# Gates and expert biases of a mixture layer through full 128x128 tiles, with three slots of its pipeline moved

**Profile.** How to read it: one execution, slowest core, us unless ns; L and a number is a source line. 1 busy time by engine, 2 the same in 40 slices (tenths; PEclk the granted TensorE clock), 3 DMA queues, 4 the chain that set the end, 5 groups by cost and what they waited for, 6 DMA issues and landing times. The chain is left out here.

```text
span 1752.2 us, 42254 instructions
## 1 busy us (share of the span) xinstructions
PE 1640.3 (94%) x14878; PEld 1216.3 (69%) x14925; DVE 1405.5 (80%) x4155; ACT 1218.3 (70%) x4793; POOL 737.1 (42%) x926
## 2 busy tenths in 40 slices
PE   8999999999899898789999999788888999999998
PEld 7886568999755565236668888556555677777777
DVE  6877887777889988998867888698899776777775
ACT  4557997666699998128984444386798766777775
POOL 2235881000266886017761111011677433444455
PEclk9999999999967999889999999989999999999999
DMA  9001000000000000000000000214000000111110
GB/s 296 1 1 39 2 2 1 2 1 2 2 2 2 2 2 1 1 1 2 2 1 2 2 2 2 93 48 192 1 1 2 1 1 13 49 49 50 51 36 26
DMA packets 16001, 43.28 MB, mean 25 GB/s; under 512 B 5680, under 2 KB 9008, under 8 KB 13872
## 3 DMA queue, kind: packets, MB, share of 16 engines
q1 hardware_dynamic: 15792, 40.58, 6.6%
HBM read 29.04 MB, written 11.53 MB: 23 GB/s over the span
## 5 line engine op out<-in xcount | busy, mean ns | idle before, releaser
L1837 POOL TENSOR_TENSOR a_probs<-a_probs,a_rinv 128x512 f32<-128x512 f32 (+1 forms) x288 | 272.2, 947 | 170.3 <-DVE a_rinv L1670 166.4
L1450 ACT ACTIVATE a_probs<-bank,a_negmax 128x128 f32<-128x128 f32 x896 | 326.7, 440 | 19.3 <-DVE a_negmax L1635 14.2
L1837 POOL TENSOR_TENSOR c_probs<-c_probs,c_rinv 128x512 f32<-128x512 f32 x192 | 200.1, 1043 | 202.4 <-DVE c_rinv L1670 199.2
L1450 ACT ACTIVATION_READ_ACCUMULATOR a_probs<-bank,a_negmax 128x1 f32 x896 | 241.7, 281 | 0.0
L1873 POOL TENSOR_TENSOR a_rstd<-a_ve,neg_half 128x1 f32<-128x1 f32 x128 | 70.3, 549 | 351.3 <-DVE a_ve L1728 350.2
L1244 PEld LDWEIGHTS bank<-const,a_probs 128*128 128x128 f32 x1024 | 117.8, 146 | 112.7 <-issue 95.3
L1244 PE MATMUL bank<-const,a_probs 128*128 128x128 f32 x1024 | 177.3, 293 | 0.4 <-DVE a_r L1709 0.4
L1477 ACT ACTIVATE c_probs_t<-bank 128x512 f32<-128x512 f32 x176 | 105.5, 600 | 86.2 <-PE bank L1244 84.1
L1639 DVE TENSOR_REDUCE a_negmax<-bank 128x4 f32<-128x512 f32 x192 | 130.0, 679 | 16.8 <-PE bank L1215 16.6
L1226 PE MATMUL bank<-state_t,w_L_ffn 128*128 128x128 f32 x1024 | 136.1, 276 | 0.0
L1677 DVE COPY a_probs_t<-bank 128x512 f32<-128x512 f32 (+1 forms) x192 | 118.3, 616 | 15.4 <-PE bank L1244 15.0
(11 more groups left out here) (286 smaller groups left out, 4317.2 us busy)
## 6 DMA issues: line engine op xcount, KB each, us to landing
space<-kept_halves SPq DMA_DIRECT2D x20, 512.0 KB, 4.4
kept_halves<-stage SPq DMA_DIRECT2D x6, 1024.0 KB, 4.3
w_L_ffn<-in_L_ffn SPq DMA_DIRECT2D x1, 3184.0 KB, 22.3
w_L_xattn<-in_L_xattn SPq DMA_DIRECT2D x1, 2050.0 KB, 9.6
kept_halves<-xq SPq DMA_DIRECT2D x2, 1024.0 KB, 4.1
kept_halves<-xqt SPq DMA_DIRECT2D x2, 1024.0 KB, 4.3
w_L_xattn<-in_L_xattn SPq DMA_DIRECT2D x1, 1536.0 KB, 8.4
ctx_t<-in_ctxT SPq DMA_DIRECT2D x1, 1024.0 KB, 12.5
```

The lines of the kernel that those rows point to most:

```text
L1450: op = act.activation(p, bank_of("scores", n)[:, j * width:(j + 1) * width], ACT.Exp, scale=-1.0 if plan.masked_by_dve(s) else 1.0, bias=n ...
L1837: pool.tensor_tensor(p, p, along(rinv[:, n % PB, 0:heads], wide(kind) // heads), ALU.mult).then_inc(sems["norm_done"], 1)
```

**Starting point.**

| what | value |
|---|---|
| time, median of 3 | 1757.18 us (1756.68 to 1761.47) |
| profiled execution, its own time | 1754.07 us |
| span of the profile | 1752.2 us |
| mean granted TensorE clock | 0.966 |
| TensorE busy, matmuls | 1640.3 us (94%) |
| VectorE busy | 1405.5 us (80%) |
| ScalarE busy | 1218.3 us (70%) |
| GpSimd busy | 737.1 us (42%) |

**Reference program.**

```python
def _L0_ffn_ref(x, router_w, gate_w, gate_b, up_w, up_b, down_w, down_b):
    ...
    router_logits = xf @ router_w.T
    probs = jax.nn.softmax(router_logits, axis=-1)
    topv, topi = jax.lax.top_k(probs, TOP_K)
    mask = jnp.zeros_like(probs).at[jnp.arange(n)[:, None], topi].set(1.0)
    probs = probs * mask
    probs = probs / (probs.sum(axis=-1, keepdims=True) + 1e-09)
    g = jnp.einsum('nd,edf->nef', xf, gate_w) + gate_b
    u = jnp.einsum('nd,edf->nef', xf, up_w) + up_b
    h = jax.nn.silu(g) * u
    expert_out = jnp.einsum('nef,efd->ned', h, down_w) + down_b
    y = jnp.einsum('ne,ned->nd', probs, expert_out)
    return y.reshape(b, s, d)
...
x = _layernorm(x + _L0_ffn_ref(x, ...), axis=-1)
```

**Patch.** For this layer the gates are written a second time by VectorE into the first 8 columns of a 128x128 tile that GpSimd filled with zeros once. TensorE turns that whole tile. ScalarE copies the 8 rows of the result into a tile of 128 partitions, also filled with zeros once, and the bias product contracts over all 128 partitions (the rows of `be` below the eighth are zeros in the input already). The other mixture layer (`lin`) keeps its narrow turn, but its bias product contracts over 128 partitions too. In the slot tables of this layer the bias product stands 1 slot ahead instead of 2, normalisation 7 slots behind instead of 6, and the turn of the state and its copy 10 behind instead of 8.

```diff
--- before.py
+++ after.py
@@ -34,7 +34,7 @@
     "h8": [("qk", 10, "act"), ("v", 5, "dve")],
     "h8p": [("qk", 10, "act"), ("v", 1, "dve")],
     "h8r": [("qk", 9, "dve"), ("v", 6, "dve")],
-    "moe": [("router", 27, "dve"), ("gateT", 4, "act"), ("biases", 2, "dve")],
+    "moe": [("router", 27, "dve"), ("gateT", 4, "act"), ("biases", 1, "dve")],
     "lin": [("router", 25, "dve"), ("gateT", 6, "act"), ("biases", 5, "dve")],
     "h64c": [("q0", 7, "act"), ("k0", 6, "act"), ("q1", 5, "act"), ("k1", 4, "act"), ("v0", 3, "act"), ("v1", 2, "act")],
     "h64m": [("q0", 10, "act"), ("k0", 9, "dve"), ("k1", 8, "act"), ("q1", 7, "dve"), ("k2", 6, "act"), ("k3", 5, "dve"), ("v0", 4, "act"), ("v2", 3, "dve"), ("v1", 2, "act"), ("v3", 1, "dve")],
@@ -77,10 +77,10 @@
 REST = {
     "output": {"all": 3, "mqa": 2, "h64c": 1, "down": 5},
     "stats": {"all": 3, "mqa": 2, "h64c": 1, "lin": 4, "h64m": 4, "down": 5},
-    "normalise": {"all": 5, "mqa": 3, "h8": 4, "moe": 6, "h64c": 3, "h64m": 6, "ffn": 6, "down": 7},
+    "normalise": {"all": 5, "mqa": 3, "h8": 4, "moe": 7, "h64c": 3, "h64m": 6, "ffn": 6, "down": 7},
     "normalise_again": {"all": 6, "mqa": 5, "h8p": 7, "moe": 8, "h64m": 7, "ffn": 4},
-    "turn": {"all": 6, "mqa": 5, "h8p": 7, "moe": 8, "h64c": 5, "h64m": 7, "down": 8},
-    "take": {"all": 6, "mqa": 5, "h8p": 7, "moe": 8, "h64c": 5, "h64m": 7, "ffn": 8, "down": 8},
+    "turn": {"all": 6, "mqa": 5, "h8p": 7, "moe": 10, "h64c": 5, "h64m": 7, "down": 8},
+    "take": {"all": 6, "mqa": 5, "h8p": 7, "moe": 10, "h64c": 5, "h64m": 7, "ffn": 8, "down": 8},
 }
 BANKS = {
     "mqa": {"scores": (0, 1, 2), "second": (4,), "values": (5,), "use": (6, 7)},
@@ -917,7 +917,8 @@
                 wsum = sb(tag + "wsum", [P, G], scope=scope)
                 winv = sb(tag + "winv", [P, G], scope=scope)
                 gatew = sb(tag + "gatew", [P, G, NE], scope=scope)
-                gatewT = sb(tag + "gatew_t", [NE, 2, S], scope=scope)
+                gatewT = sb(tag + "gatew_t", [P, 2, S], scope=scope)
+                gate_wide = sb(tag + "gate_wide", [P, 2, P], scope=scope)
             kinds = [layer.kind for layer in plan.layers]
             pieces = {plan.first[kinds.index("h64c") * G + 4 + 2 * k]: k for k in range(5)} if not last_loop else {}
             names = [plan.layers[L].name for L, _ in plan.steps]
@@ -1103,11 +1104,14 @@
                             mm = pe.matmul(bank[:, 0:64], xt, W(s, "Wr"), start=True, stop=True)
                         elif name == "gateT":
                             pe.wait_ge(sems["route_ready"], routed(s))
-                            mm = pe.transpose(bank[0:NE, 0:P], gatew[:, b, :], ident)
+                            if kind == "moe":
+                                mm = pe.transpose(bank[:, 0:P], gate_wide[:, b % 2, :], ident)
+                            else:
+                                mm = pe.transpose(bank[0:NE, 0:P], gatew[:, b, :], ident)
                         elif name == "biases":
 
                             after_reader(pe, s, "gateT")
-                            mm = pe.matmul(bank[:, 0:D], gatewT[:, b % 2, :], W(s, "be")[0:NE, :], start=True, stop=True)
+                            mm = pe.matmul(bank[:, 0:D], gatewT[:, b % 2, :], W(s, "be"), start=True, stop=True)
                         elif kind == "h64c":
                             half = int(name[1])
                             for j in range(4):
@@ -1395,7 +1399,8 @@
                             act.activation(QK[:, plan.ring(s, 2), 0, :], bank[:, 0:S], ACT.Identity, bias=W(s, "bq"))
                             op = act.activation(QK[:, plan.ring(s, 2), 1, :], bank[:, S:2 * S], ACT.Identity, bias=W(s, "bk"))
                         elif name == "gateT":
-                            op = act.activation(gatewT[:, b % 2, :], bank[0:NE, 0:P], ACT.Copy)
+                            wait_once(act, ones_ready, 1)
+                            op = act.activation(gatewT[0:NE, b % 2, :], bank[0:NE, 0:P], ACT.Copy)
                         elif kind == "h64m" and name[0] == "k":
                             i = int(name[1])
                             if plan.ahead(s):
@@ -1608,7 +1613,13 @@
 
                             link(dve.scalar_tensor_tensor(wsum[:, b:b + 1], lsum[:, b:b + 1], 1e-9, wsum[:, b:b + 1], ALU.mult, ALU.add))
                         link(dve.reciprocal(winv[:, b:b + 1], wsum[:, b:b + 1]))
-                        dve.tensor_scalar(gatew[:, b, :], pick[:, b, :], winv[:, b:b + 1], None, ALU.mult).then_inc(sems["route_ready"], 1)
+                        op = dve.tensor_scalar(gatew[:, b, :], pick[:, b, :], winv[:, b:b + 1], None, ALU.mult)
+                        if kind == "moe":
+                            wait_once(dve, ones_ready, 1)
+                            if b >= 2:
+                                after_reader(dve, s - 2, "gateT")
+                            op = dve.tensor_scalar(gate_wide[:, b % 2, 0:NE], pick[:, b, :], winv[:, b:b + 1], None, ALU.mult)
+                        op.then_inc(sems["route_ready"], 1)
 
                     def front(n):
                         s, i, kind, b = plan.unit(n)
@@ -1857,6 +1868,8 @@
 
                     if not last_loop:
                         pool.memset(neg_half[:, :], -0.5)
+                        pool.memset(gate_wide[:, :, :], 0.0)
+                        pool.memset(gatewT[:, :, :], 0.0)
                         pool.memset(ones[:, :], 1.0).then_inc(ones_ready, 1)
                         pool.wait_ge(ones_ready, 1)
                         constants_in(pool)
```

**Estimate beforehand.** TensorE was taken to set the pace in the mixture layer's 16 steps. The terms 2.4 + 1.6 - 0.6 = 3.4 us less took 1757.2 to about 1753.8 us; predicted 1753.5 us, range 1748 to 1759.

**Outcome.** New time over old: 0.9982, so close to no change.

The changed kernel takes 1754.97 us (median of 20 runs, 1749.92 to 1757.72) against 1757.92 us for the kernel before (20 runs), a ratio of 0.9982 with a 95% interval of 0.9973 to 0.9990: 3.2 us less (1.8 to 4.7). The profiled execution took 1753.20 us, its span is 1751.3 us and its mean granted clock 0.969. The forecast was 1753.5 us, from 1748 to 1759, with 0.51 on a difference within 0.3%.

The account below looks back on a forecast made before the run.

Parts of the forecast that it names:

- The full bias tile was to give 2.4 us: Bias product in the mixture layer's steps: a full tile takes most of a 0.20 us loss, 16 x 0.15 = 2.4 us.
- the 0.15 us that the forecast counted: Saving per mixture step from the full bias tile, out of 0.20 us lost at the contraction over 8 partitions.
- TensorE sets the pace: In the mixture layer's 16 steps, TensorE is busy 30.00 of 30.00 us, against 22 of VectorE and 20 of ScalarE.
- The slots were to give 1.6 us: Mixture steps: turn and bias product leave the place of ScalarE's loss; half counted back, 16 x 0.1 = 1.6 us.
- ScalarE's backlog: After its 1.28 us table load, ScalarE takes the turned state at 388.40 while gate work waits; TensorE's unit takes 0.21 us too much.
- VectorE's wait of 2.40 us: In a mixture step, VectorE's wait for ScalarE, which takes the turned state at 388.40 while gate work waits.
- The second gate operation was to cost 0.6 us: Gates' path: 16 VectorE operations of 0.23 us, plus an overlapping full weight load, charged 16 x 0.04 = 0.6 us.
- The way to the other side: Second gate operation delays each step's gate turn, 0.2 us a step, and 4 us behind: about 1763 us; slower has chance 0.13.
- The clock behind the layer did not fall as feared: The layer behind, starting at 0.53 of the clock, would be granted less still, 4 us there; part of the slower case.

Follow-up runs that it names:

- the delay alone: Kernel before with only the second gate operation added, the gate turn staying on 8 columns (the copy it writes is not read); ratio 1.0011 (1.0003 to 1.0020).

**Why the prediction was right in the time and wrong in its terms.**

The forecast of 3.4 us less stands beside 3.2 us measured, but the sum came out by other terms than those it was made of.

**The main cause of the 3.2 us is the mixture layer itself, and mostly its end.** From its first router to the last addition of an expert's output the layer took 245.4 us before and 243.1 us after, 2.3 us less, both at the full granted clock: 0.4 us in the steps that hold a router, 0.7 us in the three steps behind them and 1.2 us between the last two additions. Three parts make this up, and putting each back alone in the changed kernel shows its price (times as differences from the kernel before beside it). With the four slot entries of before, the kernel took 3.0 us more, and this stretch 3.2 us more. With the bias product back on 8 rows it took 1.8 us more, the stretch 1.3 us more. Without the second gate operation, and with the narrow gate turn, it took 1.7 us less, the stretch 1.8 us less.

- **The full bias tile was to give 2.4 us by shortening each of the 16 steps. It shortened only the last ones, and gave about 1.2 us** (1.3 and 1.2 us of the layer's stretch in two pairs of kernels, 0.6 us with the tile alone). In a step that holds a router, with this tile alone, the distance from router to router was 11.98 us, as before. TensorE did finish the bias product and the turn behind it 0.34 us sooner, more than the 0.15 us that the forecast counted, but the whole of it became a wait at the down projection (0.48 us on its weight load). The step that failed is "TensorE sets the pace". A busy share of 30.00 in 30.00 us had hidden that, once in every such step, TensorE's and ScalarE's chains end close together: from the router over the logits, the exponential, the second table load of 1.28 us and the SiLU to the waiting down projection there were 4.58 us, the same with the tile and without it. The Trainium skill, page "ScalarE: Activation LUTs", section "What ACT_TABLE_LOAD costs", gives 1283 ns for such a load; the trace agrees with 1.28 us, twice in each step. Behind the last router this chain is absent, TensorE does set the pace, and the step fell from 11.55 to 11.21 us.
- **The slots were to give 1.6 us because the copy of the turned state leaves ScalarE's backlog; alone they gave 4.2 us (2.3 to 6.2), and for two other reasons.** VectorE's wait of 2.40 us, which the forecast read as the backlog's price, was for a SiLU that ScalarE began at 387.88 us, ahead of the copy at 388.40. The first reason is the normalisation: moved alone it made the steady step 11.77 us for 11.98 and the time from the first to the 16th router 2.1 us shorter. Its 0.34 us stood on VectorE ahead of the copy of the logits, at the head of the chain through ScalarE; behind the copy it delays nobody. The second reason is the turn: moved with its copy and the bias product, but without the normalisation, it made the steady step longer, 12.08 us, and the time to the 16th router 0.8 us longer, but took away the wait of 2.26 us that TensorE had for ScalarE ahead of the last expert, which is worth 1.2 us.
- **The second gate operation was to cost 0.6 us; it costs about 1.8.** It added 0.14 us to every steady step (12.12 for 11.98 us, and 11.97 for 11.83 with the new slots), and 0.17 us to each of the last ones (11.37 for 11.20), since the gate turn came without slack behind the gates. On a turn kept at 8 columns it cost as much, so the wider tile of the turn is free and the wait is not. In the whole time, the full gate turn alone gave a ratio of 1.0014 and the delay alone 1.0011, both with intervals above 1.
- **In the steady step the change is therefore a draw, in the layer it is not:** normalisation 0.21 us off, the other slots 0.06 us on in its company, second gate operation 0.14 us on, bias tile nothing, so 11.97 us against 11.98. But only about ten of the fifteen distances between routers have this length, and the layer's end has its own.
- **That the sum came near is partly luck.** Terms of 2.4 and 1.6 us off and 0.6 us on stand beside about 1.2, 2.9 and 1.8 us in the layer's stretch: the tile was counted too high, the slots and the second gate operation too low.
- **TensorE was also granted its full clock for longer; how much of the 3.2 us this gave is not shown.** The mean granted clock was 0.9695 over the changed kernel's 20 runs, and 0.9629 to 0.9653 over four sets of 17 to 29 runs of the kernel before. Across 221 runs of all kernels, each set taken about its own mean, a microsecond more at half clock went with 0.21 us more time (0.18 to 0.24). An estimate from that: (1 - 0.9695) x 2 x 1753 = 107 us at half clock, against 124.5 us for a clock of 0.9645, are 17.5 us less, worth 3.7 us. But with the 2.3 us of the stretch that would be 6.0 us, outside the measured interval, so it cannot hold in full. Four pairs of kernels differ in the full bias tile alone: they differ by 1.8, 2.7, 0.9 and 0.7 us in time, 1.5 us in the mean, which the tile's 1.2 and 1.3 us of the stretch, in the two pairs that are at the full clock throughout it, nearly make up, although in three of the pairs the kernel with the tile had the higher clock by 0.004 to 0.006.
- **What is not settled.** Why the kernels with the full bias tile were mostly granted more (0.9688, 0.9693 and 0.9695, but 0.9666 for the changed kernel without its second gate operation, no higher than the slots alone with 0.9664) no run shows, nor which of the two mixture layers does it: the tile was tried in both at once, the first of them runs at the full clock anyway, and the second lies in a stretch (690 to 800 us) that was granted 0.80 before and 0.81 after in the two profiles. The stretches are read from one trace of each kernel, and 0.9 us between the 2.3 us of the stretch and the 3.2 us of the median is open; the measured interval covers both.
- **The way to the other side** that the forecast named, 0.2 us a step from the second gate operation, was nearly right in size (0.14) and was paid back by the normalisation's slot. The clock behind the layer did not fall as feared.

For all ten kernels the difference in this stretch lies within the interval of the measured time, with no term for the clock. The stretch goes from the first router to the last addition, and the difference is that from the kernel before (245.4 us). The clock is the mean over the runs, and that of the kernel before on the same chip where it was timed beside it:

| kernel | steady step, us | stretch, us | difference, us | mean clock (before) | measured, us (interval) |
|---|---|---|---|---|---|
| the change | 11.97 | 243.1 | -2.3 | 0.9695 | -3.2 (-4.7 to -1.8) |
| full tiles, old slots | 12.11 | 246.3 | +0.9 | 0.9688 (0.9645) | -0.2 (-2.3 to +2.1) |
| slots alone | 11.83 | 242.5 | -2.9 | 0.9664 (0.9645) | -4.2 (-6.2 to -2.3) |
| change with narrow gate turn, no second gate operation | 11.83 | 241.3 | -4.1 | 0.9666 (0.9645) | -4.9 (-6.9 to -3.0) |
| full gate turn alone | 12.12 | 248.4 | +3.0 | 0.9634 (0.9652) | +2.5 (+0.9 to +4.0) |
| full bias tile alone | 11.98 | 246.1 | +0.8 | 0.9693 (0.9652) | -0.9 (-2.8 to +0.9) |
| second gate operation alone | 12.12 | 248.1 | +2.7 | 0.9645 (0.9652) | +1.9 (+0.5 to +3.5) |
| normalisation's slot alone | 11.77 | 243.0 | -2.3 | 0.9648 (0.9653) | -1.4 (-3.7 to +0.7) |
| the other slots alone | 12.08 | 245.2 | -0.1 | 0.9650 (0.9653) | +0.7 (-1.8 to +3.2) |
| change with narrow bias product | 11.98 | 244.4 | -1.0 | 0.9632 (0.9629) | -1.4 (-3.5 to +0.7) |

In three of the profiled executions (full gate turn, full bias tile and second gate operation, each alone) the clock fell to half 2 to 4 us ahead of the last addition; the last two additions are 4.0 to 4.4 us apart there, for 3.1, so about 1 us of these three differences is the clock's. With the full bias tile alone the last addition but one came 0.6 us sooner behind the first router than before.

**What to carry to other kernels.**

Before time is taken off the engine that looks saturated, find the place in each period where its chain meets another engine's: here a copy of 8 logits on VectorE stood between two table loads on ScalarE, and a normalisation of 0.34 us ahead of it cost more than the narrow tile did. A period is read to 0.01 us from one trace, by the distance of two like rows, while the whole time of this kernel moves by 8 us from run to run; so judge each part by the period first. But do not multiply the period by the number of steps: here about ten of the sixteen steps had it, and most of the gain lay in the last steps and at the seam to the next layer. Measure the whole stretch as well, between two rows that stand at the full clock in both kernels, before a difference of 0.2% is put down to the code or to the clock. The lowest ratio of all, 0.9972, came from the changed kernel without its second gate operation.

**What the runs showed of the hardware that was not expected.**

- **A contraction over 8 partitions is dear to its neighbours, not in itself.** Its two weight loads last 0.29 us, as the full ones do (0.30 us). But they start with their matmuls and not 0.11 us ahead of them, and the full tile behind is held up in the same way. The two timelines below are of the slots alone, and of the change, at the same place:

```profile
376.73 0.29 PEld L1110 LDWEIGHTS bank<-w_L_ffn,a_gatew_t 8*128 8x128 f32 x2
376.73 0.48 PE L1110 MATMUL bank<-w_L_ffn,a_gatew_t 8*128 8x128 f32 x2
...
377.14 0.97 PEld L1226 LDWEIGHTS bank<-state_t,w_L_ffn 128*128 128x128 f32 x8
377.14 1.16 PE L1226 MATMUL bank<-state_t,w_L_ffn 128*128 128x128 f32 x8
```

```profile
389.60 0.30 PEld L1114 LDWEIGHTS bank<-w_L_ffn,a_gatew_t 128*128 128x128 f32 x2
389.70 0.39 PE L1114 MATMUL bank<-w_L_ffn,a_gatew_t 128*128 128x128 f32 x2
389.82 0.97 PEld L1230 LDWEIGHTS bank<-state_t,w_L_ffn 128*128 128x128 f32 x8
389.93 1.06 PE L1230 MATMUL bank<-state_t,w_L_ffn 128*128 128x128 f32 x8
```

  The Trainium skill, page "TensorE: Matmul & The Clock Gate", section "LDWEIGHTS (loading the stationary operand)", says that a load's time goes by its columns and not by the depth of the contraction; the trace agrees (0.29 and 0.30 us for two loads of 128 columns), and the loss of about 0.35 us lies beside the load, in its start.
- **A turn of 8 columns loses nothing of the kind:** its load of 0.08 us, and the 0.14 us of the full one, both left the same step (12.12 us).
- **The mean granted clock differs between kernels with almost the same work,** 0.9629 to 0.9695 in the means, although in both profiles the first mixture layer, where most of the edits act, ran at 1.00 throughout.
- **Start-up is uneven, too:** in the kernel after TensorE's first projections took longer, and the first normalised state came at 36.0 us where it was 33.6 before, at work that neither kernel has changed. The same 16 matmuls, before and then after:

```profile
9.85 2.05 PE L1086 MATMUL bank<-state_t,first_pack 128*128 128x128 f32 x16 [0.90 <-DVE a_ends L1540]
```

```profile
9.94 3.78 PE L1087 MATMUL bank<-state_t,first_pack 128*128 128x128 f32 x16 [0.89 <-DVE a_ends L1545]
```

  The two memsets are not the reason: the kernel with the full tiles and the old slots has them and reached its first state at 33.6 us, and the slots alone, without them, at 35.5 us. The profile gives a granted clock of 1.00 for the first 16 us of both executions, so the mean clock holds nothing of these 2.4 us.
